# Graph-attention layer on eight cores: four loads of 1 MB cut into pieces between block transfers, the last weight split one slot earlier, rows normalized ahead of their low part

**Trace summary.** The page is one execution under the profiler, slowest core; times in us unless marked ns, Lnnn a source line. Parts: engine busy times, 40 slices in busy tenths (PEclk is TensorE's granted clock), DMA queues, the critical chain, the costliest instruction groups (busy, mean ns, idle before and its releaser), DMA issues.

```text
span 228.5 us, 4788 instructions; the slowest of 8 cores (218.8 to 228.5 us)
## 1 busy us (share of the span) xinstructions
PE 199.1 (87%) x1593; PEld 137.3 (60%) x1593; DVE 171.4 (75%) x419; ACT 147.5 (65%) x352; POOL 117.7 (52%) x144
## 2 busy tenths in 40 slices
PE   6569699899879698999899849949899999899994
PEld 6457458576546566666466626626576666576663
DVE  2595699977887889498998944971797996665524
ACT  2361886646777569487877853871777998675720
POOL 2265437054240958088728670893548559562520
PEclk9979999999979999999999967995999999999999
DMA  6999303755085669847569992284607697640004
GB/s 120 314 274 297 147 1 98 178 127 155 0 224 140 204 173 238 191 104 206 121 160 231 223 225 58 53 208 119 175 4 197 169 299 173 185 183 3 0 3 184
DMA packets 16545, 35.20 MB, mean 154 GB/s; under 512 B 3964, under 2 KB 3976, under 8 KB 16520
## 3 DMA queue, kind: packets, MB, share of 16 engines
q1 hardware_dynamic: 14728, 29.38, 47.6%
q0 software_dynamic: 1792, 5.51, 9.6%
HBM read 10.75 MB, written 2.10 MB: 56 GB/s over the span
## 4 chain that ended last, share of the span: by engine, by line
PE 38%; issue 16%; ACT 14%; DVE 11%; POOL 10%; DMA 6%; SPq 4%; DVEq 0%; POOLq 0%; ACTq 0%
PE work L730 13%; ACT probs L488 9%; PE value L858 7%; PE score L818 6%; DMA x_sb<-in_x_dram 6%; PE ring L829 4%; DVE probs L597 4%; SPq L303 4%; DVE blocks L615 3%; ACT probs_t L496 3%; POOL blocks_t L398 2%; POOL wv_lo L421 2%; DVE x_sb L639 1%; POOL x_sb L335 1%; POOL wv_hi L419 1%
## 5 line engine op out<-in xcount | busy, mean ns | idle before, releaser
L488 ACT ACTIVATE probs<-probs,top 128x512 f32<-128x512 f32 x128 | 91.6, 718 | 41.9 <-DVE top L597 41.9
L597 DVE CUSTOM_DVE_ANT_0 probs<-score,mask_q 128x512 f32<-128x512 f32 x128 | 80.4, 684 | 24.0 <-PE score L818 19.1
L615 DVE STREAM_TRANSPOSE blocks<-probs 128x512 f32<-128x512 f32 x84 | 53.2, 682 | 2.8 <-ACT probs L488 2.8
L858 PE MATMUL value<-blocks_t,v_sb 128*32 128x256 f32 x384 | 34.0, 411 | 4.0 <-DMA blocks_t<-blocks 4.0
L818 PE MATMUL score<-qk 32*128 32x512 f32 x384 | 32.3, 438 | 1.9 <-DVE top L597 1.8
L858 PE MATMUL value<-probs_t,v_sb 128*32 128x256 f32 x128 | 33.8, 411 | 0.0
L398 POOL DMA_DIRECT2D blocks_t<-blocks x56 | 28.5, 514 | 9.9 <-DVE blocks L615 9.8
L829 PE MATMUL ring<-identf,probs 128*128 128x128 f32 x176 | 27.5, 284 | 4.9 <-ACT probs L488 4.0
L349 POOL TENSOR_SCALAR attn<-attn,bias_all 128x512 f32<-128x512 f32 x7 | 11.0, 1567 | 38.6 <-DVE attn L636 29.8
L829 PEld LDWEIGHTS ring<-identf,probs 128*128 128x128 f32 x176 | 18.8, 141 | 19.4 <-ACT probs L488 12.4
L818 PEld LDWEIGHTS score<-qk 32*128 32x128 f32 x384 | 16.7, 192 | 15.9 <-issue 10.6
(11 more groups left out here) (121 smaller groups left out, 332.4 us busy)
## 6 DMA issues: line engine op xcount, KB each, us to landing
blocks_t<-blocks SPq DMA_DIRECT2D x168, 96.0 KB, 2.8
blocks_t<-blocks POOLq DMA_DIRECT2D x56, 96.0 KB, 3.1
x_sb<-in_x_dram SPq DMA_DIRECT2D x2, 1024.0 KB, 9.1
x_sb<-in_x_dram SPq DMA_DIRECT2D x4, 256.0 KB, 4.0
probs<-in_L_gnn_Wq_dram SPq DMA_DIRECT2D x2, 512.0 KB, 8.1
probs<-in_L_gnn_Wk_dram SPq DMA_DIRECT2D x1, 1024.0 KB, 10.9
res<-in_adj_dram SPq DMA_DIRECT2D x1, 1024.0 KB, 13.0
blocks_t<-in_L_gnn_Wv_dram SPq DMA_DIRECT2D x1, 1024.0 KB, 17.2
```

The lines of the kernel that those rows point to most:

```text
L488: act.activation(probs[:, n % 2, j, :], probs[:, n % 2, j, :], ACT.Exp, bias=top[:, n, j:j + 1], scale=-1.0, accum_out=sums[:, n, j:j + 1] ...
L597: dve.tensor_tensor_reduce(probs[:, n % 2, j, :], score_bank[j][:, :], mask_q[:, n % T, :], -SCALE, POS_MAX, ALU.add, ALU.min, top[:, n, j ...
L615: dve.transpose(blocks[:, n // 2 % 2, :, n % 2, :, j, :].rearrange("p x y i -> p y x i"), probs[:, n % 2, j, :].rearrange("p (y x i) -> p ...
L858: mm = pe.matmul(value_bank[DH * j:DH * (j + 1), cols], v_sb[:, u // G, c, h * DH:(h + 1) * DH], transposed(pair, j, c), start=(c == 0), s ...
```

**Starting point.**

| What | Value |
|---|---|
| time, median of 2 runs | 234.41 us (232.4 to 236.41) |
| profiled execution: its time; span of its slowest core (core 0) | 230.29 us; 228.5 us |
| spans of the eight cores | 218.8 (core 2) to 228.5 us (core 0) |
| busy on core 0: PE, DVE, ACT, POOL | 87%, 75%, 65%, 52% |
| chain that ended last: PE, issue, ACT, DVE, POOL, DMA | 38%, 16%, 14%, 11%, 10%, 6% |
| PE busy and granted clock, 128 to 138 us: core 0; core 2 | 5.92 us at 0.77; 9.29 us at 1.00 |
| PE busy and granted clock, 150 to 162 us, core 0 | 8.69 us at 0.72 |
| block transfer from issue to landing, SyncE's queue, median | 2.8 us |
| issue of one block transfer by SyncE, median | 592 ns |

**Computes.**

```python
h = jnp.maximum(_layernorm(x), 0.0)
q = heads(h @ Wq + bq); k = heads(h @ Wk + bk); v = heads(h @ Wv + bv)   # 16 heads of 32
scores = jnp.einsum('bhqd,bhkd->bhqk', q, k) * scale
scores = jnp.where(adj[:, None] == 0, -jnp.inf, scores)
attn = jax.nn.softmax(scores, axis=-1)
out = jnp.einsum('bhqk,bhkd->bhqd', attn, v)     # then heads side by side: (16, 512, 512)
return x + out @ Wo + bo
```

**Modification.** Four loads (x of batch 0 again, adj of batch 1, Wo, x of batch 1 again) become four loads of 128 rows each. Piece t is issued behind the transfers of quadrant t of a pair: x[0] in pair 3 (it stood ahead of it), adj[1] in pair 4 and Wo in pair 7 (they stood ahead of their pairs), x[1] in pair 10 (it stood ahead of pair 12). Chunk 3 of Wo is split by GpSimd in slot 19 instead of 20. In slots 4 to 7 VectorE's normalization of the next row tile of batch 1 moves from the slot's end to the place right behind the four maxima, ahead of `rows_lo` and the block transposes.

```diff
--- before.py
+++ after.py
@@ -79,7 +79,7 @@
 
 RING = ring_order()
 VECTOR_COPIES = (0, 1)
-OUTPUT_WEIGHTS_AT = {18: (0, 1), 19: (2,), 20: (3,)}
+OUTPUT_WEIGHTS_AT = {18: (0, 1), 19: (2, 3)}
 ATTENTION_AT = {9: 0, 12: 1, 16: 2, 20: 3, 24: 4, 28: 5}
 RESIDUAL_AT = {9: 0, 10: 1, 12: 2, 13: 3}
 LAST_RESIDUAL_AT = {26: 0, 27: 1, 28: 2, 29: 3}
@@ -256,12 +256,25 @@
 
         @block.sync
         def _(sp):
-            def load_adj(b):
-                sp.dma_start(adj_sb(b), adj[b].rearrange("(t p) n -> p t n", p=P)).then_inc(adj_in, DMA)
-
-            def load_residual(b):
-                sp.dma_start(residual(b)[:, :, :], x[b].rearrange("(t p) n -> p t n", p=P)).then_inc(
-                    last_res_in if b == B - 1 else res_in, DMA)
+            def load_piece(pair, t):
+
+                rows = slice(t * P, (t + 1) * P)
+                if pair == 3:
+                    if t == 0:
+                        sp.wait_ge(mask_ready, T)
+                    sp.dma_start(residual(0)[:, t, :], x[0, rows, :]).then_inc(res_in, DMA)
+                if pair == 4:
+                    if t == 0:
+                        sp.wait_ge(ring_full, ring_number(("h", 7)) + 1)
+                    sp.dma_start(adj_sb(1)[:, t, :], adj[1, rows, :]).then_inc(adj_in, DMA)
+                if pair == 7:
+                    if t == 0:
+                        sp.wait_ge(mask_ready, 2 * T)
+                    sp.dma_start(staged("o")[:, t, :], Wo[rows, :]).then_inc(w_in["o"], DMA)
+                if pair == 10:
+                    if t == 0:
+                        sp.wait_ge(w_split["o"], T)
+                    sp.dma_start(residual(1)[:, t, :], x[1, rows, :]).then_inc(last_res_in, DMA)
 
             def store(b, t):
                 sp.wait_ge(out_ready, b * T + (t + 1))
@@ -275,7 +288,7 @@
             sp.dma_start(staged("k"), Wk.rearrange("(c p) n -> p c n", p=P)).then_inc(w_in["k"], DMA)
             for i, v in enumerate((bq, bk, bv)):
                 sp.dma_start(bias_rows[i * G:(i + 1) * G, :], v.rearrange("(g p) -> g p", p=P)).then_inc(bias_in, DMA)
-            load_adj(0)
+            sp.dma_start(adj_sb(0), adj[0].rearrange("(t p) n -> p t n", p=P)).then_inc(adj_in, DMA)
             sp.dma_start(staged("v"), Wv.rearrange("(c p) n -> p c n", p=P)).then_inc(w_in["v"], DMA)
             sp.dma_start(bo_all[:, :], bass.AP(tensor=bo.tensor, offset=bo.offset,
                                                ap=[[0, P], [1, D]])).then_inc(bo_in, DMA)
@@ -283,12 +296,6 @@
             sp.dma_start(x_sb[:, :, :], x[1].rearrange("(t p) n -> p t n", p=P)).then_inc(x_in, DMA)
 
             for n in range(BLOCK_SLOTS):
-                if n == 9:
-                    sp.wait_ge(ring_full, ring_number(("h", 7)) + 1)
-                    load_adj(1)
-                if n == 15:
-                    sp.wait_ge(mask_ready, 2 * T)
-                    sp.dma_start(staged("o"), Wo.rearrange("(c p) n -> p c n", p=P)).then_inc(w_in["o"], DMA)
                 if n == 3:
 
                     sp.wait_ge(w_split["v"], SPLITS["v"])
@@ -301,12 +308,7 @@
                             for a in range(T):
                                 there, here = block_move(pair, quad, a)
                                 sp.dma_start(there, here).then_inc(blocks_in[pair % 2][quad], DMA)
-                if n == 6:
-                    sp.wait_ge(mask_ready, T)
-                    load_residual(0)
-                if n == 24:
-                    sp.wait_ge(w_split["o"], T)
-                    load_residual(1)
+                        load_piece(pair, quad)
             for b in range(B):
                 for t in range(T):
                     store(b, t)
@@ -331,7 +333,7 @@
 
             def residual_bias(b, t, landed, ready):
                 pool.wait_ge(bo_in, DMA)
-                pool.wait_ge(landed, DMA)
+                pool.wait_ge(landed, T * DMA)
                 pool.tensor_tensor(residual(b)[:, t, :], residual(b)[:, t, :], bo_all[:, :],
                                    ALU.add).then_inc(ready, 1)
 
@@ -414,7 +416,7 @@
                     residual_bias(0, RESIDUAL_AT[n], res_in, res_ready)
                 for c in OUTPUT_WEIGHTS_AT.get(n, ()):
 
-                    pool.wait_ge(w_in["o"], DMA)
+                    pool.wait_ge(w_in["o"], T * DMA)
                     pool.wait_ge(work_full, WORK.index(("v", 7)) + 1)
                     pool.tensor_copy(w_hi["o"][:, c, :], staged("o")[:, c, :]).then_inc(output_hi_done, 1)
                     pool.wait_ge(output_hi_done, c + 1)
@@ -576,7 +578,7 @@
                                          qk[:, u % QK_SLOTS, hi, :], ALU.add, ALU.subtract).then_inc(qk_split, 1)
 
             def convert_mask(b, t):
-                dve.wait_ge(adj_in, (b + 1) * DMA)
+                dve.wait_ge(adj_in, DMA + b * (T * DMA))
                 dve.tensor_scalar(mask_q[:, t, :], adj_sb(b)[:, t, :], 0, MASKED, ALU.is_equal,
                                   ALU.mult).then_inc(mask_ready, 1)
 
@@ -675,6 +677,10 @@
                 maximum(n, 1)
                 maximum(n, 2)
                 maximum(n, 3)
+                for t in APPLY_AT.get(n, ()):
+                    dve.wait_ge(rstd_ready, 2)
+                    dve.tensor_scalar(x_sb[:, t, :], x_sb[:, t, :], moments[:, t, 0:1], rstd[:, t:t + 1],
+                                      ALU.subtract, ALU.mult).then_inc(rows_ready, 1)
                 for kind, nth in SIDE_AT.get(n, []):
                     if kind == "h":
                         rows_lo(nth, ring_bank_of((kind, nth)))
@@ -701,10 +707,6 @@
                         dve.wait_ge(rstd_ready, 1)
                         dve.wait_ge(ln_step, (2 * T + 1) + 2 * T)
                         dve.tensor_scalar(var_eps[:, :], moments[:, :, 1], EPS, None, ALU.add).then_inc(ln_step, 1)
-                for t in APPLY_AT.get(n, ()):
-                    dve.wait_ge(rstd_ready, 2)
-                    dve.tensor_scalar(x_sb[:, t, :], x_sb[:, t, :], moments[:, t, 0:1], rstd[:, t:t + 1],
-                                      ALU.subtract, ALU.mult).then_inc(rows_ready, 1)
 
             u = UNITS - 1
             reciprocals(u)
```

**Predicted.** Two TensorE waits were taken to set the pace where the change acts. Gains of 4 to 5 us plus 1.5 us, less some as another core becomes slowest, made 5.5 us: 228.9 us, range 223.5 to 234.

**Outcome.** The edit saved 1.3% of the run time.

Timed side by side, the kernel after takes 228.01 us (median of 11 runs) and the kernel before 230.27 us (median of 10): ratio 0.987, 95% interval 0.981 to 0.993. The 234.41 us of the first two runs of the kernel before lay in the upper part of its spread (228.75 to 236.41 us over ten runs). Executions more than 1.5% above the fastest of their kernel, or in which one half of the cores was longer at a lower clock, count as disturbed and are left out of every ratio, so that 0.987 is not the quotient of the two medians (0.990), and of the kernel with Wo whole, whose profiled execution was such a one, only the ratio is used. The spans of the eight cores were 218.8 to 228.5 us before and are 217.9 to 226.2 us after, with core 5 the slowest.

A forecast was written before the change was run, and what follows sets the result against it.

The forecast's parts named there:

- the likeliest outcome of the forecast: Whole kernel: faster by over 2%, chance 0.57; within 2% had 0.36, slower by over 2% had 0.07.
- the 1.5 us of the forecast: Slots 5 to 7: normalizing earlier fits VectorE's wait and releases TensorE's row transposes, about 0.5 us each, 1.5 us in all.
- The mis-sized term: Gain from normalizing earlier, releasing TensorE's row transposes (1.78 us of wait): counted for slots 5 to 7 only, 1.5 us.
- The stall of slot 18: Slot 18, TensorE idle 3.97 us for pair 7's transfers behind Wo: pieces leave 1 to 2.5 us, gaining 4 to 5.
- the 2.5 us that the forecast counted for the lower clock: Slot 18 after the wait: score products (1.65 us) and value products (about 3.5 us) would take about half at full clock.
- some microseconds of room: Pairs 3, 4 and 10: some microseconds more room for the transfers, since their next slots hold projections.
- The split of chunk 3 one slot earlier: Slot 19: should bring nothing; output product starts right behind GpSimd's low part of the attention, and its 3.31 us wait stays.
- The early landing of x of batch 1: x[1] landing earlier is absorbed by GpSimd's other waits; no gain counted.
- The way to the other side: Pairs 3, 7 and 10, all cores: pieces delay last quadrants, values stall 2 us with lowered clock, 239 us.

**Why the time fell by 1.3% and not by the 2.3% of the forecast.**

The forecast was 228.9 us from 234.41, a gain of 5.5 us; timed side by side the change took the kernel from 230.27 to 228.01 us (ratio 0.987, 0.981 to 0.993). The time lies in the forecast range, near its middle, but the likeliest outcome of the forecast, faster by over 2%, did not come, and the gain was made in another place than it said. That 228.01 us lies so close to 228.9 us is luck: the forecast started from 234.41 us, 4.1 us above the kernel before as timed side by side, and took off 3.2 us too much.

**Main cause: the rows normalized ahead of their low part.** With this move alone the kernel took 226.11 us, ratio 0.986 (0.978 to 0.994), as much as the whole change; the other parts without it gave 0.994 (0.990 to 0.998). The forecast had the mechanism and gave it 1.5 us: VectorE fills its wait for ScalarE's high part with the next tile's normalization, and TensorE's row transposes are released sooner. Measured, slots 4 to 8 fell from 32.6 to 30.3 us in the mean of the cores, 2.3 us. The rows of core 1, at the full clock there in both kernels, show how; first before, slots 7 and 8, VectorE and TensorE:

```profile
70.74 0.69 DVE L569 SCALAR_TENSOR_TENSOR h_lo<-ring,h_hi 128x512 fp32r<-128x512 f32 x1 [0.72 <-ACT h_hi L446]
...
73.76 0.79 DVE L706 TENSOR_SCALAR x_sb<-x_sb,moments,rstd 128x512 f32<-128x512 f32 x1
...
74.60 0.66 PE L754 MATMUL ring<-identf,x_sb 128*128 128x128 f32 x4 [1.78 <-DVE x_sb L706]
```

then after:

```profile
67.85 0.54 DVE L682 TENSOR_SCALAR x_sb<-x_sb,moments,rstd 128x512 f32<-128x512 f32 x1
68.65 0.69 DVE L571 SCALAR_TENSOR_TENSOR h_lo<-ring,h_hi 128x512 fp32r<-128x512 f32 x1 [0.26 <-ACT h_hi L448]
...
70.58 0.60 PE L756 MATMUL ring<-identf,x_sb 128*128 128x128 f32 x4
```

In each of slots 5 to 7 VectorE's wait falls by 0.46 us. In slot 7 the normalization itself also took 0.54 us in its new place against 0.79 us at the slot's end. So on core 1 slots 5 and 6 gave 0.4 us each and slot 7 gave 0.7 us, together the 1.5 us of the forecast (1.2 us in the mean of the cores). The mis-sized term is what the forecast left out of its sum, slot 8: there TensorE's wait of 1.78 us ahead of the row transposes was gone, its next scores came sooner, and slot 8 fell from 6.9 to 5.8 us in the mean of the cores, 0.7 us on six of them and 2.3 us on two.

With the move alone, slots 4 to 8 gave 2.5 us of the 3.2 us that the ratio stands for. Slot 18 was 1.4 us shorter there and slot 21 0.6 us longer; both differ from kernel to kernel without a pattern that these runs explain.

**The stall of slot 18.** The forecast put most of its gain, 4 to 5 us, here: TensorE idled 3.97 us on the slowest core for block transfers that stood behind the 1 MB of Wo, and then ran at the lower clock. This step failed in size. The longest wait of a core fell from 4.2 to 2.77 us, slot 18 from 10.4 us on the slowest core before to 8.4 us on the slowest core after, and only from 7.3 to 6.7 us in the mean of the cores. Of the 2.5 us that the forecast counted for the lower clock, the part in the score products came back (0.97 us instead of 1.65 on the slowest cores); the larger part did not: on four cores of the kernel after the value products behind the wait still took 3.2 to 3.6 us, against 1.9 us on the others. Nor do the runs tie the shorter wait to the cut of Wo: with Wo whole again the ratio was 0.987, that of the kernel after, with the rows moved alone, every load whole, slot 18 averaged 5.9 us, and with Wo in pieces and only chunk 3 split in slot 20 again it averaged 7.5 us, with waits of up to 3.6 us. The forecast took the stall of one core in one execution for a fixed cost of that load; the longest such wait of a core lay anywhere from 0 to 4.2 us over the eight cores of the kernel before.

**What the forecast left out: the loads have consumers of their own.** It said that pairs 3, 4 and 10 had some microseconds of room, and looked at the block transfers only. But VectorE converts the mask of batch 1 in slot 12 and needs all of adj, whose pieces now stand behind the transfers of pair 4. It waited 0.8 to 4.6 us for them, 2.3 us in the mean of the cores, where it had not waited at all; slots 12 to 17 grew from 30.4 to 32.1 us. The early rows made this worse, since they bring slot 12 forward by more than the transfers: with them VectorE was ready for the mask at 98.1 us in the mean of the cores and adj had landed at 100.3 us, without them at 100.5 and 101.0 us, so that the same pieces cost 0.8 us of wait. That is how two parts that gained 1.4% and 0.6% when timed alone came to 1.3% together, though the intervals are too wide to show the shortfall by the times alone; the slots show it.

The queue itself is shown by two runs. With adj whole again, ahead of pair 4, the wait moved to the block transfers, slot 12 took 11.2 us and all the gain was lost (ratio 1.001). With x of batch 0 whole again in the gap behind pair 2, slot 12 was back at 5.9 us, and the kernel took 223.91 us, ratio 0.972 (0.963 to 0.981). So the move that cost time is that of x of batch 0: its 1 MB left a stretch in which the transfer engines were then little used (share 0.36 on the slowest core) for one in which they became full (0.95 and 1.04). Whether the place or the cut into pieces did it was not told apart. Nor is it that load alone: adj had landed at 89.8 us in the mean of the cores before the change and at 98.2 us with x whole and adj in pieces, 0.9 us ahead of VectorE, so the pieces of adj had used up nearly all the room, and those of x took a further 2.1 us. The page "DMA: Bandwidth & Descriptors" of the Trainium skill, section "Queues, rings and completion order", says that each transfer engine takes the descriptors of a queue in the order of its ring; this case's traces agree, in that the last transfers of pair 4 and the last pieces of adj change places as the ones that come too late, depending on which is issued first.

**Right.** The split of chunk 3 one slot earlier is worth nothing that these runs resolve: the output product starts right behind the low part of the attention in either order, after 3.3 us of wait, and with the split put back the ratio was 0.986. The early landing of x of batch 1 was absorbed: slots 22 to 30 went from 48.0 to 47.9 us. The way to the other side that the forecast named, values stalled by the pieces, came true in part, though not in the pairs it named (3, 7 and 10 on all cores): on two cores TensorE had a second wait for block transfers, of 1.6 and 2.2 us, in slot 12, for those of pair 4.

**Open.** The kernel with x of batch 0 whole (0.972) and the one with the rows alone (0.986) have intervals that overlap, and their slowest cores' spans in the profiles are 224.2 and 223.8 us. Whether the pieces of adj, Wo and x of batch 1 add to the gain of the rows was not settled, nor where the pieces and the split alone make their 0.6%.

**What to carry to other kernels.**

When a load is moved on a queue, list for every transfer behind it who needs it and when, the load's own consumer included; cutting it into pieces does not help if the pieces leave a little used stretch of the transfer engines for a full one. A gain in pace ahead of a transfer-bound stretch is partly turned into a wait there, so such parts have to be timed together as well as alone. And a stall seen on the slowest core of one profile is to be compared with the other cores before it is counted as a cost that a change can remove.

**What the runs showed of the hardware that was not expected.**

The transfer engines of a core were full for 20 us (share 0.95 and 1.04, at 230 and 184 GB/s) while TensorE was still busy 8.85 and 9.19 of each 10 us; the cost came at the next consumer. The last piece of adj, issued by 95.73 us on core 5, let VectorE start only at 103.27 us, 7.5 us later. With x of batch 0 back in the gap it was 2.8 us (97.74 to 100.54 us on that kernel's slowest core).
